# Attention scores of two heads computed in turns and handed over as a pair

**Profile.** One profiled execution on the slowest core, in us unless ns is written; L12 is line 12 of the kernel. 1 busy time (PEld: TensorE's weight loads), 2 busy tenths in 40 slices (PEclk: granted clock), 3 DMA queues, 4 the chain that ended last, 5 costly groups with the idle time before them and its releaser, 6 DMA issues. The chain is left out here.

```text
span 6441.3 us, 78281 instructions
## 1 busy us (share of the span) xinstructions
PE 4846.4 (75%) x20996; PEld 2368.4 (37%) x20996; DVE 4591.2 (71%) x17033; ACT 3136.1 (49%) x5068; POOL 593.1 (9%) x519
## 2 busy tenths in 40 slices
PE   6488887876488648866586787688638877885999
PEld 5344443343134223432243344234313433442444
DVE  2222228997899779978897899799969997997000
ACT  1011115774377437744475577467626764774000
POOL 0000001110011101101010111011001101110000
PEclk8788885565566556655565556556655665565999
DMA  2211010000000000000000000000000000001211
GB/s 92 116 40 40 40 43 2 2 3 19 1 2 3 19 1 2 3 19 2 1 3 20 2 3 3 19 2 3 17 4 2 3 16 5 2 2 60 83 66 59
DMA packets 67571, 132.75 MB, mean 21 GB/s; under 512 B 22829, under 2 KB 44993, under 8 KB 61410
## 3 DMA queue, kind: packets, MB, share of 16 engines
q1 hardware_dynamic: 36198, 80.74, 3.5%
q10 hardware_dynamic: 30876, 46.65, 2.0%
HBM read 82.53 MB, written 44.83 MB: 20 GB/s over the span
## 5 line engine op out<-in xcount | busy, mean ns | idle before, releaser
L932 ACT ACTIVATE junk<-gap,thr 128x512 bf16<-128x512 f32 (+14 forms) x1440 | 1802.8, 1252 | 832.4 <-DVE thr L1030 818.5
L823 PE MATMUL at_ps_s<-at_kt,at_qt 32*128 32x512 f32 (+3 forms) x2560 | 1974.9, 929 | 140.9 <-DVE gap L997 97.7
L823 PEld LDWEIGHTS at_ps_s<-at_kt,at_qt 32*128 32x128 f32 x2560 | 727.4, 308 | 991.7 <-issue 754.4
L806 POOL TENSOR_SCALAR gap<-gap,row_max 128x1792 f32<-128x1792 f32 (+15 forms) x512 | 592.3, 1173 | 4342.3 <-DVE row_max L1003 2678.4
L841 PE MATMUL at_ps_t<-at_id_sb,prob 128*128 128x128 f32 x4352 | 988.5, 382 | 0.0
L853 PE MATMUL at_ps_o<-pt,v_sb 128*32 128x128 f32 x8704 | 598.7, 360 | 518.0 <-ACT pt L920 511.2
L1043 DVE MAX8 cand<-near 128x8 f32<-128x128 f32 (+20 forms) x5280 | 937.0, 252 | 4.4
L920 ACT ACTIVATE pt<-at_ps_t 128x512 f32<-128x512 f32 x1088 | 629.0, 592 | 610.3 <-PE at_ps_t L841 609.1
L997 DVE TENSOR_SCALAR_CACHE_REDUCE gap<-at_ps_s 128x1024 f32<-128x1024 f32 (+7 forms) x768 | 693.2, 903 | 259.0 <-PE at_ps_s L827 198.4
L841 PEld LDWEIGHTS at_ps_t<-at_id_sb,prob 128*128 128x128 f32 x4352 | 712.3, 196 | 192.0 <-issue 177.4
L1134 DVE SCALAR_TENSOR_TENSOR prob<-gap,cut,prob 128x512 f32<-128x512 f32 (+14 forms) x480 | 652.3, 1414 | 109.0 <-DVE flag L1097 87.3
(11 more groups left out here) (164 smaller groups left out, 3616.4 us busy)
## 6 DMA issues: line engine op xcount, KB each, us to landing
qk_d<-qk SPq DMA_DIRECT2D x16, 1024.0 KB, 3.9
xin<-x SPq DMA_DIRECT2D x16, 512.0 KB, 3.9
xt_d<-xt ACTq DMA_DIRECT2D x16, 512.0 KB, 2.7
h_xt<-xt_d ACTq DMA_DIRECT2D x4, 2048.0 KB, 14.0
w_sb<-wqk SPq DMA_DIRECT2D x8, 1024.0 KB, 6.8
at_kt<-qk_d SPq DMA_DIRECT2D x8, 1024.0 KB, 5.3
at_qt<-qk_d SPq DMA_DIRECT2D x8, 1024.0 KB, 7.4
at_d<-ot ACTq DMA_DIRECT2D x128, 64.0 KB, 1.6
```

What stands on the lines that cost most here:

```text
L806: nc.gpsimd.tensor_scalar(gap[:, s % 3, r, 0:n], gap[:, s % 3, r, 0:n], -1.0, row_max[:, s % 2, r:r + 1], ALU.mult, ALU.add).then_inc(gap_ ...
L823: mm = pe.matmul(ps_s[:, ch % 2, k:k + w], qt[rows, q0:q0 + P], kt[rows, k0 + k:k0 + k + w], start=True, stop=not diagonal, skip_group_che ...
L932: nc.scalar.activation(junk[:, 0:N], gap[:, s % 3, r, 0:N], ACT.Sign, bias=thr[:, s % 3, r:r + 1], scale=-1.0, accum_out=sums[:, s % 2, n, ...
```

**Timings so far.**

| what | us |
|---|---|
| profiled execution, its span | 6441.3 |
| measured time, median of three | 6442.14 |
| PE busy over the span | 4846.4 (75%) |
| DVE busy over the span | 4591.2 (71%) |
| ACT busy over the span | 3136.1 (49%) |
| attention stage, 940 to 5870 us: length | 4930 |
| DVE busy in it | 4263.42 |
| PE busy in it | 3605.52 |
| ACT busy in it | 2983.36 |
| score products (line 823), busy | 1974.9 |
| score reads (line 997), busy | 693.2 |

**Computes.**

```python
H = 32; HKV = 8; HD = D // H; MASK_OUT = 0.9; MIN_REMAIN = 128
...
draft = jnp.einsum('bhqd,bhkd->bhqk', qr, kr)
causal_future = qi[:, None] < ki[None, :]
draft = draft + jnp.where(causal_future, neg, jnp.asarray(0.0, dtype))
num_remain = max(min(Sq, MIN_REMAIN), Sq - int(Sq * MASK_OUT))
_, draft_indices = jax.lax.top_k(draft, num_remain)
...
scores = jnp.einsum('bhqd,bhkd->bhqk', qr, kr) / np.sqrt(HD).astype(np.float32) + mask
attn = jax.nn.softmax(scores, axis=-1)
out = jnp.einsum('bhqk,bhkd->bhqd', attn, v)
```

**Change tried.** The pieces of a tile are numbered so that two heads follow each other chunk by chunk, and TensorE works on two pieces at a time: 512 columns of one head into one buffer, then 512 columns of the other head into the other. Both diagonal products (the causal mask, added by a matmul with an identity) come after them. A pair starts when all pieces ahead of it have been read. The pieces of VectorE follow the same list. Of a following tile, one pair is computed ahead, as two pieces were.

```diff
         def pieces(s):
 
             out, n = [], plan.chunk0[s]
-            for r in range(R):
+            for first in range(0, R, 2):
                 for k0 in range(0, plan.keys[s], CHUNK):
-                    out.append((r, k0, min(CHUNK, plan.keys[s] - k0), n))
-                    n += 1
+                    for r in (first, first + 1):
+                        out.append((r, k0, min(CHUNK, plan.keys[s] - k0), n))
+                        n += 1
             return out
+
+        def pairs(s):
+
+            out = pieces(s)
+            return [out[i:i + 2] for i in range(0, len(out), 2)]
...
-                def scores(s, piece):
-                    r, k0, n, ch = piece
+                def scores(s, pair):
+
                     q0 = P * plan.tile[s]
-                    rows = slice(HD * r, HD * r + HD)
-
-                    pe.wait_ge(scores_read, PRIMED + CH * g + (ch - 1 if ch >= 2 else 0))
+                    _, k0, n, ch = pair[0]
+                    pe.wait_ge(scores_read, PRIMED + CH * g + ch)
                     for k in range(0, n, 512):
                         w = min(512, n - k)
                         diagonal = k0 + k + w == plan.keys[s]
-                        mm = pe.matmul(ps_s[:, ch % 2, k:k + w], qt[rows, q0:q0 + P], kt[rows, k0 + k:k0 + k + w],
-                                       start=True, stop=not diagonal, skip_group_check=True)
+                        last = k + 512 >= n
+                        for r, _, _, ch in pair:
+                            rows = slice(HD * r, HD * r + HD)
+                            mm = pe.matmul(ps_s[:, ch % 2, k:k + w], qt[rows, q0:q0 + P], kt[rows, k0 + k:k0 + k + w],
+                                           start=True, stop=not diagonal, skip_group_check=True)
+                            if last and not diagonal:
+                                mm.then_inc(scores_ready, 1)
                         if diagonal:
-
-                            mm = pe.matmul(ps_s[:, ch % 2, k + w - P:k + w], idb_sb, cz_sb,
-                                           start=False, stop=True, skip_group_check=True)
-                    mm.then_inc(scores_ready, 1)
+                            for r, _, _, ch in pair:
+
+                                pe.matmul(ps_s[:, ch % 2, k + w - P:k + w], idb_sb, cz_sb,
+                                          start=False, stop=True, skip_group_check=True).then_inc(scores_ready, 1)
...
-                for piece in pieces(0):
-                    scores(0, piece)
+                for pair in pairs(0):
+                    scores(0, pair)
...
-                    ahead = [(k + 1, p) for p in pieces(k + 1)[2 if k else 0:]] if k + 1 < NB else []
+                    ahead = [(k + 1, p) for p in pairs(k + 1)[1 if k else 0:]] if k + 1 < NB else []
                     if 0 <= k - 2 < NB:
                         turn_inverse(k - 2)
-                        blocks(k - 2, block_runs(k - 2)[0], ahead[:2])
+                        blocks(k - 2, block_runs(k - 2)[0], ahead[:1])
                         spread_inverse(k - 2)
-                        ahead = ahead[2:]
+                        ahead = ahead[1:]
...
-                    for piece in pieces(k + 2)[:2] if k + 2 < NB else []:
-                        scores(k + 2, piece)
+                    for pair in pairs(k + 2)[:1] if k + 2 < NB else []:
+                        scores(k + 2, pair)
```

**Estimate beforehand.** VectorE was taken to bound the attention stage. Waits of 41 plus 12 us per group, less some 12 us and a clock allowance, left about 33 us, times eight groups 260 us: 6700 us, range 6560 to 6880.

**After the run.** Change in run time: +3.0%.

The changed kernel took 6634.13 us, the median of four runs (6628.48 to 6642.85), beside 6443.05 us for the kernel before: a ratio of 1.0304 with a 95% interval of 1.0289 to 1.0318, 191 us slower. The profiled execution has a span of 6626.7 us.

What follows compares the result with a forecast made beforehand.

Steps and rivals of the forecast that it cites:

- VectorE sets the pace: Attention stage: VectorE is busy for 4263 of 4930 us and waits for scores only 255 us.
- Products of two heads overlap: Score products on TensorE: heads on different row groups run at once, making TensorE faster by up to a third in scores.
- staircase: Score products of two heads: eight instructions end in five steps of 0.85 us instead of eight.
- Nothing is prepared behind the masking pass: Large tiles: after the second read VectorE has 2.35 us of masking; a first head without diagonal needs 3.4 plus 0.3 us.
- way to the other side: Score products: nearer four abreast or high clock, pair ready within masking; today's waits halve, 6320 us; faster given 0.07.
- The sum of waits: Score waits: three pairs per large tile add 1.4 to 2.6 us each, 41 us per group over eight large tiles.
- Pairs with a diagonal: Score pairs with diagonal products: complete after about 4.9 us, against 2.35 us of masking left to VectorE.
- The small tiles: Score waits in the small tiles: 12 us per group of heads, on top of the large tiles' 41 us.
- deductions: Per group of heads: some 12 us of today's 32 us go away, and the clock is considered, leaving about 33 us.
- the one for the clock: Added waits per group: lowered because the clock is not always the lower one; no separate size given.

**Why the kernel got slower, and where the prediction was right and wrong.**

The forecast was 6700 us in a range of 6560 to 6880, slower with a chance of 0.88. Measured were 6634.13 us beside 6443.05 us.

**The cause.** The two score buffers are treated as one: TensorE starts neither before both have been read. It had filled one during VectorE's MAX8 search before; now it stands idle until the second read, and then needs longer than the masking pass that VectorE has left to do. Score products had 1000.6 us of idle time of TensorE before them until VectorE had read (97.7 us before), and VectorE, which sets the pace, waited 460 us for scores instead of 255. Taken part by part: the new numbering of the pieces alone took 6400.4 us; the wait for both buffers added to it, with heads computed one after the other, 6761.8 us, 361 more; the turns on top, with both diagonal products at the end, which is the changed kernel, 6634.1 us, 128 less. With turns kept, but each head waiting for its own buffer and handed over behind its own diagonal, the kernel took 6414.6 us, ratio 0.9964 (0.995 to 0.9979). So the turns are not what costs; the shared wait and the joint hand-over of the pair are.

**VectorE sets the pace: right.** Its busy time did not move (4591.2 and 4593.1 us), and it waited 205 us longer for scores and 10 us less for the value products, for 191 us of time. TensorE's score products got 959 us cheaper (1974.9 to 1016.3 us busy) on an engine that was not the limit. The Trainium skill, TensorEngine Tiling (Array Packing), section PSUM Bottleneck, says that tiling speeds up TensorE but not the reading of PSUM. The trace agrees: the reads were 693.2 us busy before and 690.5 after.

**Products of two heads overlap: right in kind, too small in size.** The prediction had a staircase, eight instructions in five steps of 0.85 us instead of eight, and called that a saving of up to a third (it is three eighths). The two heads go side by side: eight instructions in 3.78 us, 3.4 of which are four steps, and busy time fell by 49%. The Trainium skill, TensorEngine Tiling (Array Packing), section Key Properties, says that different tiles of the array can load weights and multiply in parallel; the trace agrees with those 3.78 us.

**Nothing is prepared behind the masking pass: right.** For a pair without diagonal 3.4 + 0.3 us of products and hand-over were set against 2.35 us of masking, a wait of about 1.4 us; the trace has 1.60, as eight products took 3.78 us. The prediction's way to the other side, a pair ready within the masking pass, did not come about. The kernel before with nothing but the wait for both buffers took 6902.1 us, with 678 us of score waits.

**The sum of waits: the term that was mis-sized.** The prediction had three pairs in each large tile wait 1.4 to 2.6 us, 41 us per group of heads; the waits of the changed kernel's trace in these tiles, added up, are 31 us per group. Pairs without diagonal waited longer than its 1.4 us, 2.2 us on average (139.0 us in 64 waits), as most masking passes are shorter than 2.35 us. Pairs with a diagonal were the oversized part: it had them ready after about 4.9 us, hence the 2.6. At the full 1024 columns VectorE's read starts 4.17 us after the masking pass does:

```profile
3194.25 1.81 DVE L1049 SCALAR_TENSOR_TENSOR near<-gap,thr 128x1536 f32<-128x1536 f32 x1
...
3198.42 1.23 DVE L1007 TENSOR_SCALAR_CACHE_REDUCE gap<-at_ps_s 128x1024 f32<-128x1024 f32 x1 [2.37 <-PE at_ps_s L838]
```

In most large tiles the chunk with the diagonal is shorter (640 columns waited 0.55 and 0 us), and over 128 such pairs the wait is 0.8 us on average. The small tiles, put at 12 us more per group, grew by about 2. After deductions the forecast was 33 us more per group, 260 us over eight groups; the score waits grew by 205 / 8 = 26 us. Of its deductions, the one for the clock (from 41 to 33 us) was given no working, and no run shows it by itself. That the total came nearer than its parts is in part luck.

**A gain that was not seen.** Two heads following each other chunk by chunk let the end of one run beside the start of the next where no diagonal stands between: with the new numbering alone score products were busy for 1690.6 us instead of 1974.9, and the kernel took 47 us less.

**A second half of the cause that was not seen.** The prediction named only the wait at the start of a pair as the cost, though it priced a pair with a diagonal as handed over whole (4.9 us). With that wait alone taken back the kernel still took 6542.3 us, since in pairs with a diagonal the first head's hand-over, which comes with its diagonal product, stands behind the second head's last columns: those waits stayed at 313 us (314 in the changed kernel). Handing over each head by itself, without taking back the wait, made it worse: 6693.4 us, as the diagonal product between the heads' last columns ended their overlap. Start and hand-over have to be undone together. The Trainium skill, TensorE: Matmul & The Clock Gate, section Part 3: Packing small matmuls — row/col tiling, says that matmuls start and end strictly in program order. The traces agree: with the head start, six instructions still stood before both diagonal products, and the wait was 2.35 us; with the diagonal moved ahead it was 0.66 us.

**The clock: no part in it.** The attention stage was granted 0.58 of full speed on average before and 0.59 after, and the score pairs shown ran at 0.50 (1.2 GHz) in both.

**What to carry to other kernels.**

When two buffers feed a slower engine, pairing them halves the producer's time and still loses if the pair shares its wait: compare the time from the last read to the first hand-over (here 3.9 us) with the work that the consumer has left before it needs the data (here 2.3 us), not the producer's busy time. Keep a wait and a hand-over for each buffer, and look at both; taking back one of the two gave back only half (6542 us) or nothing (6693 us), both gave 6415 us. An order that puts different row groups next to each other, with waits untouched, was the cheapest part and the fastest (6400 us); computing in turns on top of it, even with waits and hand-overs apart, gained nothing more (6415 us).

**What the runs showed of the hardware.**

Float32 products with 32 rows each on neighbouring row groups ran almost fully side by side when they alternated: the mean of one instruction stays at 930 ns while the busy time of all 2560 falls from 1974.9 to 1016.3 us. The diagonal product between them (bf16, over all 128 rows) ended the overlap: with it put between the last products of two heads, the second head's began 0.22 us behind its start (3231.39 and 3231.61 us) and took 2.07 us on its own, and all score products were 1358.8 us busy instead of 1016.3.

The mean granted clock stayed though TensorE had less to do: in the attention stage its busy time fell from 3604 to 2646 us, in a stage 194 us longer, and the mean clock was 0.58 and 0.59. In the score pairs shown it was 0.50, the lower level of 1.2 GHz, before the change and after.
